# Expert scores with the centroids as weights in four column tiles, in a transformer kernel with two expert layers

### What is the reference?

```python
# 8192 tokens, D = 128, E = 8 experts, C = 1024 tokens each
norm = layer_norm(feat, ln_g, ln_b)            # feat is itself a layer norm of x
scores = norm @ centroids.T                    # 8192 x 8
for e in range(E):                             # balanced assignment
    s = where(taken, -inf, scores[:, e])
    idx = top_k(s, C)
    taken[idx] = True
# routed tokens go through layer norm, D -> 512 -> D with gelu, and back to their rows
```

### What was edited?

The centroids are padded with zeros to 32 columns and become the weights; the four turned tiles of a step move through them, each in a column tile of its own, so that one 128 x 128 block holds the scores of four tiles, with experts on the partitions. ScalarE copies this block out of PSUM, TensorE turns it back with one transpose, and VectorE puts the 128 x 32 values where the scores are kept. The steps are written out instead of looped.

```diff
-            "cent": keep("cent", [P, E]),
+            "cent": keep("cent", [P, 32]),
+        k["scores"] = keep("scores", [P, E, TILES])
...
+            sp.wait_ge(cent_cleared, 1)
+            sp.dma_start(k["cent"][:, 0:E], d["centroids_t"]).then_inc(k["norm_consts"], 16)
...
+            dve.memset(k["cent"][:], 0.0).then_inc(cent_cleared, 1)
...
-        p_sc = ps("p_sc")
+        sc_t = [sb(f"sc_t{i}", [P, P]) for i in range(2)]
+        p_sct = [ps(f"p_sct{i}") for i in range(2)]
+        p_sc = [ps(f"p_sc{i}") for i in range(2)]
...
         def plan(eng, turn):
-            with eng.Fori(0, steps // NB - 1) as i:
-                for b in range(NB):
-                    turn(NB * i + b, b, i)
-            for b in range(NB):
-                turn(steps - NB + b, b, steps // NB - 1)
+            for g in range(steps):
+                turn(g, g % NB, g // NB)
...
         VectorE, turn(g, b, i), behind the four normalisations of group g:
+                    if not isinstance(g, int) or g >= 2:
+                        place(g - 2, b % 2)
+                def place(g, par):
+                    dve.wait_ge(scores_turned, g + 3)
+                    dve.tensor_scalar(scores[:, :, at(GROUP * g, GROUP)], p_sct[par][:, 0:P].rearrange("p (j e) -> p e j", j=GROUP)[:, 0:E, :],
+                                      0.0, None, ALU.add).then_inc(placed, 1)
...
                 plan(dve, turn)
-                dve.wait_ge(scored, steps + 2)
-                dve.tensor_scalar(scores[:, :, :], p_sc[:, :].rearrange("p (n e) -> p e n", e=E), 0.0, None, ALU.add).then_inc(kept, 1)
+                place(steps - 2, 0)
+                place(steps - 1, 1)
+                dve.wait_ge(placed, steps + 2)
...
         TensorE:
+                def turn_scores(g, par):
+                    pe.wait_ge(scores_copied, g + 3)
+                    pe.wait_ge(placed, g + 1)
+                    pe.transpose(p_sct[par][:, 0:P], sc_t[par][:], k["ident"][:]).then_inc(scores_turned, 1)
                 def turn(g, b, i):
                     if not isinstance(g, int) or g < steps - 1:
                         turn_rows(g + 1, b + 1)
                     pe.wait_ge(copied, g + 3)
+                    pe.wait_ge(scores_copied, g + 1)
                     for j in range(GROUP):
-                        mm = pe.matmul(p_sc[:, at((GROUP * g + j) * E, E)], norm_t[b % 2][:, j, :], k["cent"][:],
-                                       start=True, stop=True)
+                        mm = pe.matmul(p_sc[b % 2][32 * j:32 * j + 32, 0:P], k["cent"][:], norm_t[b % 2][:, j, :], start=True, stop=True)
                     mm.then_inc(scored, 1)
+                    if not isinstance(g, int) or g >= 1:
+                        turn_scores(g - 1, 1 - b % 2)
...
         ScalarE, behind the copy of the turned rows of group g:
+                    act.wait_ge(scored, g + 3)
+                    act.wait_ge(scores_turned, g + 1)
+                    act.activation(sc_t[b % 2][:], p_sc[b % 2][:, 0:P], ACT.Identity).then_inc(scores_copied, 1)
```

More of the change, by code:

```diff
@@ L131, in load_x @@
     measured = sem("x_measured")
+    cent_cleared = sem("cent_cleared")
     x_dram = d["L0_attn_a_x"].rearrange("b (t p) d -> p (b t) d", p=P)
@@ L141, in _ @@
             sp.dma_start(k["bias"][:], d["L0_ffn_ln_b"].rearrange("(d a) -> d a", a=1)).then_inc(k["norm_consts"], 16)
-            sp.dma_start(k["cent"][:], d["centroids_t"]).then_inc(k["norm_consts"], 16)
+            sp.wait_ge(cent_cleared, 1)
+            sp.dma_start(k["cent"][:, 0:E], d["centroids_t"]).then_inc(k["norm_consts"], 16)
             for name in ("digits", "weight", "before", "lanes", "place", "eighth"):
@@ L627, in normalise_for_experts @@
         norm_t = [sb(f"norm_t{i}", [P, GROUP, P]) for i in range(2)]
-        scores = sb("scores", [P, E, TILES])
+        scores = k["scores"]
+        sc_t = [sb(f"sc_t{i}", [P, P]) for i in range(2)]
+        p_sct = [ps(f"p_sct{i}") for i in range(2)]
         flip = sb("flip", [P, E, TILES], I32)
@@ L637, in normalise_for_experts @@
         scored = sem(f"scored_{tag}")
+        scores_copied = sem(f"scores_copied_{tag}")
+        scores_turned = sem(f"scores_turned_{tag}")
+        placed = sem(f"scores_placed_{tag}")
         kept = sem(f"scores_kept_{tag}")
@@ L654, in _ @@
             def _(sp):
-                for counter in (copied, scored):
+                for counter in (copied, scored, scores_copied, scores_turned, placed):
                     sp.sem_inc(counter, 2)
@@ L678, in turn @@
                                           k["shift_2"][:, at(n)], ALU.mult, ALU.add).then_inc(norm_done, 1)
+                    if not isinstance(g, int) or g >= 2:
[4 more added lines that the diff above has]
+                                      0.0, None, ALU.add).then_inc(placed, 1)
                 plan(dve, turn)
-                dve.wait_ge(scored, steps + 2)
-                dve.tensor_scalar(scores[:, :, :], p_sc[:, :].rearrange("p (n e) -> p e n", e=E), 0.0, None, ALU.add).then_inc(kept, 1)
+                place(steps - 2, 0)
+                place(steps - 1, 1)
+                dve.wait_ge(placed, steps + 2)
+                dve.tensor_scalar(flip[:], scores[:].bitcast(I32), 31, -2**31, ALU.arith_shift_right, ALU.bitwise_or).then_inc(kept, 1)
                 dve.wait_ge(kept, 1)
-                dve.tensor_scalar(flip[:], scores[:].bitcast(I32), 31, -2**31, ALU.arith_shift_right, ALU.bitwise_or).then_inc(kept, 1)
+                dve.tensor_tensor(key[:], scores[:].bitcast(I32), flip[:], ALU.bitwise_xor).then_inc(kept, 1)
                 dve.wait_ge(kept, 2)
-                dve.tensor_tensor(key[:], scores[:].bitcast(I32), flip[:], ALU.bitwise_xor).then_inc(kept, 1)
-                dve.wait_ge(kept, 3)
                 dve.tensor_scalar(flip[:], key[:], 16, 0xffff, ALU.arith_shift_right, ALU.bitwise_and).then_inc(kept, 1)
                 dve.tensor_scalar(scores[:].bitcast(I32), key[:], 0xffff, None, ALU.bitwise_and).then_inc(kept, 1)
-                dve.wait_ge(kept, 5)
+                dve.wait_ge(kept, 4)
                 dve.tensor_copy(k["high_key"][:], flip[:]).then_inc(kept, 1)
@@ L713, in turn, with finish @@
                     pe.wait_ge(copied, g + 3)
+                    pe.wait_ge(scores_copied, g + 1)
                     for j in range(GROUP):
-                        mm = pe.matmul(p_sc[:, at((GROUP * g + j) * E, E)], norm_t[b % 2][:, j, :], k["cent"][:],
-                                       start=True, stop=True)
+                        mm = pe.matmul(p_sc[b % 2][32 * j:32 * j + 32, 0:P], k["cent"][:], norm_t[b % 2][:, j, :], start=True, stop=True)
                     mm.then_inc(scored, 1)
+                    if not isinstance(g, int) or g >= 1:
+                        turn_scores(g - 1, 1 - b % 2)
+                def finish():
+                    turn_scores(steps - 1, 1)
                 plan(pe, turn)
+                finish()
             @block.scalar
```

### What did one profiled run look like?

One profiled execution on the slowest core, in us unless ns is written; L12 is line 12 of the kernel. 1 busy time (PEld: TensorE's weight loads), 2 busy tenths in 40 slices (PEclk: granted clock), 3 DMA queues, 4 the chain that ended last, 5 costly groups with the idle time before them and its releaser, 6 DMA issues. The chain is left out here.

```text
span 1559.0 us, 35123 instructions
## 1 busy us (share of the span) xinstructions
PE 1181.6 (76%) x11324; PEld 787.3 (51%) x11324; DVE 923.3 (59%) x2788; ACT 696.9 (45%) x1450; POOL 731.0 (47%) x712
## 2 busy tenths in 40 slices
PE   0899999999999969369888912729996747889890
PEld 0344444444444439137666712629995715656770
DVE  4566676666666753786775033835556487777302
ACT  0566766667667633612223404635553342222240
POOL 0577777777777750025545610025550004544751
PEclk9999999999999985568989965959997557889995
DMA  5000000000000003101122140000002201211217
GB/s 145 1 1 0 0 0 0 0 0 0 0 0 0 1 2 107 31 15 53 57 61 53 60 122 11 0 10 1 0 0 55 84 2 28 69 47 44 65 52 224
DMA packets 67973, 54.53 MB, mean 35 GB/s; under 512 B 12864, under 2 KB 57280, under 8 KB 67904
## 3 DMA queue, kind: packets, MB, share of 16 engines
q1 hardware_dynamic: 51392, 32.70, 7.8%
q0 software_dynamic: 8192, 16.79, 3.7%
q10 hardware_dynamic: 8320, 4.19, 0.9%
HBM read 32.69 MB, written 20.97 MB: 34 GB/s over the span
## 5 line engine op out<-in xcount | busy, mean ns | idle before, releaser
L319 POOL TENSOR_TENSOR patt_aa<-patt_aa,causal_aa 128x512 f32<-128x512 f32 x256 | 319.2, 1274 | 100.8 <-DVE patt_aa L443 100.8
L443 DVE TENSOR_TENSOR patt_aa<-p_second_aa,first_aa 128x512 f32<-128x512 f32 x384 | 247.4, 686 | 163.1 <-ACT first_aa L376 161.4
L1268 POOL DMA_INDIRECT rows_e<-norm_rows,index_e x128 | 122.8, 960 | 369.7 <-DVE index_e L979 334.9
L376 ACT ACTIVATE first_aa<-p_first_aa 128x512 f32<-128x512 f32 x384 | 208.5, 596 | 146.2 <-PE p_first_aa L534 142.4
L534 PE MATMUL p_first_aa<-q_t_aa,k_t_aa 32*128 32x512 f32 x768 | 217.2, 642 | 30.6 <-ACT first_aa L376 30.6
L534 PE MATMUL p_second_aa<-q_t_aa,k_t_aa 32*128 32x512 f32 x768 | 233.8, 641 | 0.0
L1275 POOL DMA_INDIRECT ffn_rows<-yb_e,index_e x128 | 129.5, 1011 | 64.3 <-issue 39.9
L1180 PE MATMUL p_cnt_e<-reach_e,ones_e 128*128 128x240 bf16 x448 | 88.4, 335 | 83.7 <-DVE reach_e L1025 83.7
L1101 PE MATMUL p_h_e<-rows_t_e,w_e 128*128 128x512 f32 x256 | 141.3, 671 | 0.2
L553 PEld LDWEIGHTS p_z_aa<-patt_aa,v_aa 128*32 128x32 f32 x3072 | 74.7, 109 | 124.0 <-issue 68.3
L1111 PE MATMUL p_y_e<-w_e,hid_e 128*128 128x128 f32 x1024 | 135.3, 275 | 0.0
(11 more groups left out here) (238 smaller groups left out, 2273.2 us busy)
## 6 DMA issues: line engine op xcount, KB each, us to landing
norm_rows<-norm_n SPq DMA_DIRECT2D x32, 256.0 KB, 2.3
w_e<-L_ffn_w SPq DMA_DIRECT2D x32, 256.0 KB
buf_r<-ffn_rows SPq DMA_DIRECT2D x16, 512.0 KB, 6.1
out<-x ACTq DMA_DIRECT2D x8, 512.0 KB, 8.5
rows_e<-norm_rows,index_e POOLq DMA_INDIRECT x128
ffn_rows<-yb_e,index_e POOLq DMA_INDIRECT x128
b_e<-L_ffn_b SPq DMA_DIRECT2D x16, 64.0 KB
lanes<-c_lanes SPq DMA_DIRECT2D x1, 256.0 KB, 3.1
```

The costliest lines, as they stand in the source:

```text
L319: pool.tensor_tensor(patt[n % LAG][:, b, :, :], patt[n % LAG][:, b, :, :], causal[:, None, :].broadcast_to([P, 4, P]), ALU.mult).then_inc( ...
L376: act.activation(first[n % 2][:, b, :], p_first[b][:], ACT.Identity).then_inc(first_copied, 1)
L443: dve.tensor_tensor(patt[n % LAG][:, b, :, :].rearrange("p h q -> p (h q)"), p_second[(2 * n + b) % ROOMS][:], first[n % 2][:, b, :], ALU. ...
L1268: pool.indirect_dma_start(rows[lpar][:, j, :], None, norm_rows, bass.IndirectOffsetOnAxis(ap=list_of(l, lpar)[:, j:j + 1], axis=0)).then_i ...
```

### How long did it take before?

| what | value |
|---|---|
| median of 3 runs | 1566.62 us (1564.44 to 1566.9) |
| profiled execution, its own time | 1560.79 us |
| profiled execution, span | 1559.0 us |
| TensorE matmul busy | 1181.6 us (76%) |
| VectorE busy | 923.3 us (59%) |
| ScalarE busy | 696.9 us (45%) |
| first normalising stage, start of the first tile to the end of the scores' copy | 582.28 to 624.28 us |
| second one, the same | 1195.12 to 1237.14 us |

### What was predicted before the run?

The prediction took TensorE as the limit before, then TensorE and VectorE alternating at 3.4 us instead of 2.46 a step: about 11.5 us a layer, 23 us for two, giving 1589 us, range 1574 to 1600 us.

### Did it help?

New time over old: 1.0131, so slower.

The changed kernel takes 1584.39 us (median of 9 runs, 1580.05 to 1586.4), the kernel before, with runs beside these, 1562.73 us (median of 10, 1558.69 to 1566.9). The ratio is 1.0131, 95% interval 1.0114 to 1.0148: slower by about 20.5 us.

The account below looks back on a forecast made before the run.

Parts of the forecast that it names:

- TensorE is the limit: Normalising stage before the change: a step of four tiles repeats every 2.46 us, with TensorE busy 20.00 of 20 us.
- the scores would shrink: TensorE's scores in each step: from 1.57 us to about 0.6 at half clock, about 0.3 at clock 1.00.
- the two engines would take turns: Normalising stage: TensorE waits for VectorE to place and normalise, so a step takes 3.4 us instead of 2.46.
- two handovers of 0.1: Between TensorE and VectorE in each step: about 0.2 us of the 3.4 us period.
- ScalarE's two copies would hide: Normalising stage: ScalarE's two copies per step fit inside the 3.4 us period.
- 11.5 us a layer: Loss per layer from group 3 to 15, over 12 to 13 periods; two layers make 23 us.
- the last chain: End of the stage: last scores copy, transpose and placing cost little more than the 512-element copy replaced.
- the low clock: Normalising stage: with less steady work, about half busy, TensorE should stay at the low clock, 0.50.
- Its sharpest rival: Normalising stage: wider matmuls lift the clock to 1.00, period 2.5 us, time 1568 us; chance within 0.2% 0.09.

### Why was the prediction right?

The measured outcome is 1.31% slower (1.14 to 1.48), about 20.5 us. The main cause is the order of VectorE's work: it has one queue and places the scores of group g-2 before it normalises group g+1, and those scores are the last thing that TensorE's turn before yields. TensorE and VectorE, overlapped before, take turns, and a step takes 3.41 instead of 2.46 us. Two runs show it from both sides. With the placing one group later and nothing else edited, the kernel took 1531.8 us, 2.0% below the kernel before, with a step of 1.49 us; TensorE's clock rose to 1.00 in it, so this gain is not the order's alone. With the old form of the scores, the steps written out and a wait added that makes VectorE follow TensorE in the same way, it took 1597.64 us, 2.2% above, with a step of 3.83 us. Without the wait that kernel has a step of 2.45 us, and the clock is 0.50 in both: here the alternation alone makes 1.38 us a step.

- The prediction said that TensorE is the limit before, at 2.46 us a step. The trace bears it out: VectorE and ScalarE waited for it, and it for nobody.
- It said that the scores would shrink from 1.57 to about 0.6 us at half clock and 0.3 at full. The rows have 0.58 (603.46 to 604.04) and 0.35. On swapping the operands the Trainium skill (TensorEngine Tiling, When to Use Tiling) lists, for a moving side of 32 columns, the swap together with four column tiles. Here 8 columns were padded to 32, and the rows agree that the product gets shorter; turning the result back comes on top of it.
- It said that the two engines would take turns, 3.4 us a step. Measured: 3.41. The parts differ a little and cancel: 1.05 for the turning instead of 0.89, 0.58 for the scores instead of 0.6, 0.52 instead of 0.4 for the transpose up to the start of the placing, 1.22 instead of 1.32 for placing and normalising, which overlap by 0.08 us, and 0.04 for the handover to TensorE, where two handovers of 0.1 had been counted (the other one lies in the 0.52).
- It said that ScalarE's two copies would hide. They did in the changed kernel (2.47 us idle before them), and became the limit once the order was mended.
- It forecast 11.5 us a layer and 1589 us in all; measured were 10.17 and 9.80 us a layer and 1584.39 us. It started from 1566.62 us, the median of three runs of the kernel before, where ten runs have 1562.73: that is 3.9 of the 4.6 us between forecast and measurement. In the stages themselves two terms were mis-sized. First, the prediction held the clock at 0.50 throughout; one step in each layer ran at 1.00 and took 2.58 us, 0.83 less. Second, it said that the last chain costs little more than the copy that it replaces. It costs less: from the weight loads of the last turning to the first operation on the keys 4.55 us instead of 5.29, since the last two groups of scores are shorter by 1 us each. Against this, VectorE began its last normalising of the first layer 0.36 us late, with an idle time of 0.26 us for which the trace shows no wait; that is the difference between the two layers.
- It expected the low clock because the work would be less steady, and argued from attention, busy for over 90% of the time at 1.00. The clock came out as said but for one step, while the reason isn't borne out: the same stage of the kernel before was busy for 20.00 of 20 us at 0.50. That the clock stayed low was in part luck.
- Its sharpest rival was a clock of 1.00 for the whole stage, with a period of 2.5 us and the time near 1568 us. The mechanism is real and did not happen here: with two matmuls whose result nobody reads put into each gap the clock mostly rose, the step took 2.58 us, and the kernel took 1563.95 us in the median, no different from the kernel before within the interval (0.9987 to 1.0070); in three of its ten executions it stayed near 1580 us. The low clock so carries most of the visible loss (3.41 against 2.58 us a step), but only because the alternation puts TensorE's own durations into the ring. In the changed kernel the clock rose to 1.00 just before 588 us, TensorE then stood idle for 1.31 us twice, up to 589.59 and up to 592.17 us, and in the second of these waits the clock fell back to 0.50. The Trainium skill (TensorE: Matmul & The Clock Gate, HAM oscillation — how this bites in real kernels) tells of a kernel whose clock is throttled again in each wait for a DMA behind a short burst of matmuls. The fall seen here is of that kind, though the waits are for VectorE and shorter than the DMA waits told of there.
- Writing out the loop had no cost: the kernel before with its 16 steps written out took 1560.95 us, ratio 0.9977 (0.9961 to 0.9992). Its stages are 0.26 us shorter in all; the rest of that small gain isn't explained.

What the change brings without the alternation of TensorE and VectorE is the difference between the written-out kernel before and the changed kernel with the later placing: 1560.95 to 1531.8 us, 29 us. By the traces it is the step of 2.45 us at half clock against 1.49 us at full clock. How much of that is the smaller work and how much the clock wasn't separated by a run. At the low clock the ring of ScalarE ran at 1.73 us once (585.05 to 586.78, start of scores to start of scores), before TensorE turned any scores back; TensorE's own work at that clock adds up to about 2.0 us, an estimate from 1.05 for the turning, 0.58 for the scores and 0.3 to 0.5 for the transpose. By this estimate the smaller work would be worth about half of the 0.96 us and the clock the other half.

### What carries over to other kernels?

When a result comes back to an engine that also feeds the producer, count in which turn of the producer it is ready and put its use far enough behind in the consumer's queue: here an operation of 0.19 us, placed one group too early, cost 53 us against the same kernel with it one group later, the rise of the clock included. Cutting the work of the busiest engine didn't pay here, because a new ring ran through it; add up the ring before the busy times. After such a cut look in the trace for two engines that wait for each other in every step.

### What did the runs show of the hardware?

- In the kernel before TensorE was busy 20.00 of 20 us and stayed at a granted clock of 0.50, the 1.2 GHz level; each step has four transposes of 128 columns and eight passes of 8 columns. With the scores in column tiles and the later placing the clock went to 1.00, the 2.4 GHz level, about 4 us after TensorE's first work in the stage, and held there with 7.99 of 10 us busy. In these two a full row of busy time does not say that the clock is up.
- With the same program and inputs, the kernel with the filling matmuls came out in two bunches, 1557 to 1567 and 1579 to 1580 us, by whether the clock held; in one execution one stage held 1.00 nearly to its end and the other lost it half way (mean 0.66 over 600 to 620 us).
- Four tiles' scores in four column tiles, eight passes of 128 columns, took 0.35 us at full and 0.58 us at half clock from their first weight load to the next operation's.
- On VectorE the normalising, which uses nothing that the placing writes, started 0.11 us after the placing began, though the placing lasts 0.19 us: together they take 1.22 us, not 1.30.
